# The last two units of a graph kernel multiplied one behind the other, and eight count pieces moved behind them

## The chip, the core and the metric

The kernel runs on one core of a Trainium2 chip. The metric is device microseconds (us) of one launch; the figure quoted is the median of several runs. The engines are named as in the profile: PE (TensorE matmul), PEld (its weight loads), DVE (VectorE), ACT (ScalarE), POOL (GpSimd) and SP (SyncE, which here only issues transfers).

## What is computed

Two graph layers over 6250 nodes of width 96 and 106250 edges, sorted by destination. Cut to its core, the reference is:

```python
# layer 0
h    = gelu(x @ W_pre + b_pre)
aggr = segment_sum(h[src] * edge_attr, dst)
x1   = x + aggr
y    = gelu(gelu(x1 @ W1 + b1) @ W2 + b2)
x    = layernorm(x + (x1 + y))
# layer 1
deg  = segment_sum(1, dst);  dinv = rsqrt(max(deg, 1))
t    = x @ W_lin.T + b_lin
agg  = segment_sum(t[src] * dinv[src] * dinv[dst], dst)
out  = layernorm(x + relu(agg + x @ W_root.T + b_root))
```

## The kernel before

**Layer 0 by units.** The edges are cut into 167 units of 5 tiles of 128 edges; the last unit (166) has 10 edges only. For each unit POOL gathers rows of `h` into `gath` (L910), DVE builds a one-hot matrix of the destinations (`hot`, L1322, for the last unit L1329), multiplies the gathered rows by the edge values into `msg` (`multiply`, L1346, for the last unit L1350), and PE sums the edges of a destination by 5 matmuls (10 instructions in the trace, the values being f32) into `seg` or `seg_odd` (`unit`, L1559). DVE then adds that bank to the running sums `sumT` (`add`, L1366). From unit 108 on (`AHEAD`) the one-hot and the product are made a unit ahead of the sums.

**The node stage by chunks.** As soon as all edges of a chunk of nodes are in, its layer 0 is finished (`step0`): 14 chunks (0 to 13) of 2 to 4 tiles of 128 nodes. For the last chunk it starts on DVE with `colsT` (L1139, needs every `add`). It goes through two matmuls with a gelu each (L1630, L1519), a layer norm on DVE, a transpose on PE (L1649), and the layer-1 products (L1519, L1657), and ends when DVE has written three bf16 parts of `t`, whose sum is `t`, into `early_late` (L1188 to L1194).

**Layer 1 by counts.** The sum of layer 1 is a product of `t` with a matrix that counts the edges between nodes; these counts were built earlier and lie in HBM. A *piece* is the product of one chunk's parts with the counts of a *span* of 250 destinations (25 spans): for a chunk of two tiles, 6 matmuls of 250 columns (`sum_piece`, L1615) into one of the banks `bank_q0`, `bank_q1` and `edges_ps`. DVE then adds the bank to `sumT` or `upper` (`dense`, L1468; L1462 joins two partial sums). The next piece in the same bank waits for that addition (`begin_run`).

**The last stage by sets.** 11 sets (0 to 10) of 5 blocks of 125 destinations each (the last two have 3 and 2) are finished in turn (`step1`): PE transposes the set's part of `sumT` into a bank (phase 0, `turn_set`, L1676), and adds what is missing of the counts straight into it (phases 1 and 2, `add_counts`, L1698): sets 0 to 4 still lack the last two chunks (60 matmuls, set 4: 54), sets 5 to 10 only the last (30). DVE then applies relu, adds the residual and takes the statistics (phase 3, L1214 to L1220), POOL works out mean and variance, ACT takes the root (phase 4, L1038), DVE the reciprocal and the shift (phase 5, L1238 and L1240), ACT normalizes (phase 6, L1043, 5 instructions) and SP stores the rows (phase 7). Pieces of chunk 12 are therefore made only for spans 12 to 24, those of sets 5 to 10.

**The order.** `schedule()` writes one list of items by hand-set rules, and every engine goes through that list and emits its own instructions for each item, in this order. For each of the last sets the list has phases 0 to 3 of set `c`, then phases 5 to 7 of set `c - 1`, then phase 4 of set `c`. `credit` sets how many pieces are put around a unit; what is left of them after the last unit comes before the last chunk's chain.

Of the kernel before, what the change touches and what calls it, by code (L numbers as in the profile page):

```python
# [63 lines left out]
AHEAD = 108  # L64
ZS = 5
# [106 lines left out]
def schedule():  # L172
# [68 lines left out]
    for u in range(ALL_UNITS):  # L241
# [14 lines left out]
        credit += CREDIT[u > built]  # L256
# [6 lines left out]
        for i in range(slots):  # L263
# [7 lines left out]
            if AHEAD <= u + 1 < ALL_UNITS:  # L271
                if i == 2:
                    order += [("add", g) for g in range(WIDE, GROUPS) if added[g] == u + 1]
                elif i == 3:
                    order.append(("hot", u + 1))
                elif i == 5:
                    order.append(("product", u + 1))
            if i < len(pairs):
                order.append(("pair", pairs[i]))
                for k in range(STORES):  # L280
                    if last_pair_of(k) == pairs[i]:
                        stored[k] = u + 1
# [10 lines left out]
    while open_run or pick(2 * ALL_UNITS, 1) is not None:  # L293
        next_piece(2 * ALL_UNITS, 1)
    flush(2 * ALL_UNITS)
# [5 lines left out]
    behind = {0: ((0, 0), (0, 1)), 1: ((0, 2),), 5: ((0, 3), (0, 4), (1, 0), (1, 1)), 12: ((1, 2),)}  # L301
    for p in phases_of(CUTS - 1):
        order.append(("step0", p, CUTS - 1))
        order.extend(("step1",) + step for step in behind.get(p, ()))
    done = [x[2] for x in order if x[0:2] == ("step1", 1)]
    for c in range(FINALS + 1):
        if c < FINALS:
            if c >= EAGER:
                step1(c, 0)
            elif c not in done:  # L310
                step1(c, 1)
            step1(c, 2, 3)
        if 1 <= c <= FINALS:
            step1(c - 1, 5, 6, 7)
        if c < FINALS:
            step1(c, 4)
# [3 lines left out]
def build(nc, x, xT_in, src, dst, first, tile_first, tile_rows, edge, edge_tail, W_pre, b_pre, W1, b1, W2, b2,  # L320
          WlinT, b_lin, WrootT, b_root, out):
    with ExitStack() as ctx:
# [257 lines left out]

        def bank_of(r):
            if r < one_bank:
                return 1
            return (r - one_bank) % 2 if r < two_banks else (r - two_banks) % 3
# [82 lines left out]
        def set_bank(c):  # L667
            return (bank_q[0], bank_q[1], edges_ps, seg, seg_odd, bank_a, bank_b)[c % 7]
# [832 lines left out]
        def _(pe):  # L1501
# [158 lines left out]
            def turn_set(n, c):  # L1660

                if n < FINALS:
                    hold(s_dense, len(runs))
# [6 lines left out]
                elif c >= 5:  # L1670
                    hold(s_t, n // FINALS * CUTS + CUTS)
                    hold(s_base, n // FINALS * CUTS + CUTS)
# [123 lines left out]
```

## Time and profile before

| | |
|---|---|
| median of 3 runs | 1137.09 us (1136.48 to 1138.6) |
| the profiled execution, its own time | 1129.96 us |
| its span, first to last instruction | 1128.2 us |
| PE, PEld busy | 83%, 71% of the span |
| POOL, DVE, ACT busy | 73%, 64%, 42% of the span |
| mean granted TensorE clock | 0.899 of 2.4 GHz |

The profiled execution is shorter than the runs of the table's first line, so differences are worked out inside that execution and then put onto the median. Busy shares are means over stages with different limits: POOL is busy until its last gather is issued at about 1073 us, and ACT is hardly used in the ten slices before the last one or two. What the change does must be read in the last 55 us.

### The profile page before, as it was taken

To read this page: it belongs to the slowest core of one execution; us is meant where nothing else is said; L and a number is where in the kernel's file an instruction comes from. 1 tells how busy PE (TensorE), PEld (TensorE's weight loads), DVE (VectorE), ACT (ScalarE), POOL (GpSimd) and SP (SyncE) were. 2 spreads that over 40 slices of the span, in tenths; PEclk is the share of its full clock that TensorE was granted. 3 is DMA by queue.
4 is the path that set the end of the run, shared out by engine and by line. 5 is a ranking of instruction groups with operands and counts; after the bars stand their busy time and mean duration, and the time that the engine had idled before them with its cause. 6 is when DMAs were issued, how large, how long until landed. Compare 5 with 4: busy or idle time off the path is not lost.

```text
span 1128.2 us, 21033 instructions
## 1 busy us (share of the span) xinstructions
PE 940.1 (83%) x7410; PEld 796.8 (71%) x7847; DVE 720.8 (64%) x1521; ACT 476.8 (42%) x893; POOL 828.2 (73%) x908
## 2 busy tenths in 40 slices
PE   5776677767777887888898889899999989799795
PEld 5754455444455775675677678899999979799685
DVE  8867788667777667656566666624336454546656
ACT  1356677665665566556465555500000010001106
POOL 7877777777777777777777777777777777777703
PEclk9988988787886999796699999999999989789998
DMA  9457877665666868777788899898999988677834
GB/s 289 108 147 234 269 227 259 196 217 171 234 211 205 260 217 273 238 254 237 247 263 249 262 316 300 258 298 257 264 269 294 265 236 237 186 200 183 215 82 103
DMA packets 185720, 260.27 MB, mean 231 GB/s; under 512 B 68650, under 2 KB 163882, under 8 KB 179018
## 3 DMA queue, kind: packets, MB, share of 16 engines
q1 hardware_dynamic: 158328, 215.61, 59.3%
q0 software_dynamic: 26992, 42.82, 15.9%
q8 instruction: 61, 1.00, 0.4%
q10 hardware_dynamic: 290, 0.44, 0.1%
q14 instruction: 49, 0.40, 0.1%
HBM read 173.15 MB, written 85.62 MB: 229 GB/s over the span
## 4 chain that ended last, share of the span: by engine, by line
PE 39%; POOL 31%; issue 12%; ACT 8%; DVE 6%; DMA 3%; DVEq 1%; SPq 1%; ACTq 0%
POOL gath L910 28%; PE bank_q L1615 21%; ACT counts_raw L1000 5%; PE seg_odd L1559 3%; PE edges_ps L1615 3%; PE seg L1559 3%; PE bank_q L1591 3%; PE bank_b L1591 2%; POOL gath L895 2%; DVE hots_raw L1444 2%; DMA gath<-table_h,srcs 2%; ACT stage L1043 1%; PE bank_a L1519 1%; DMA piece_raw<-counts_hbm 1%; DVE hots_raw L1442 1%
## 5 line engine op out<-in xcount | busy, mean ns | idle before, releaser
L910 POOL DMA_INDIRECT gath<-table_h,srcs x806 | 783.8, 972 | 245.5 <-issue 243.7
L1615 PE MATMUL bank_q<-piece_raw,early_late 128*96 128x250 bf16 x2805 | 338.3, 273 | 2.8 <-DVE early_late L1194 1.0
L1615 PEld LDWEIGHTS bank_q<-piece_raw,early_late 128*96 128x96 bf16 x2805 | 304.9, 124 | 2.7 <-DMA piece_raw<-counts_hbm 0.7
L1000 ACT CAST counts_raw<-bank_q 128x490 bf16<-128x490 f32 x300 | 185.3, 618 | 200.2 <-PE bank_q L1591 198.2
L1000 ACT CAST counts_raw<-bank_b 128x490 bf16<-128x490 f32 x300 | 186.1, 620 | 48.5 <-PE bank_b L1591 46.8
L1591 PE MATMUL bank_q<-hots_raw 128*128 128x245 bf16 x626 | 135.0, 300 | 79.7 <-ACT counts_raw L1000 56.7
L1444 DVE TENSOR_TENSOR hots_raw<-counters,kb 128x1960 bf16<-128x1960 bf16 (+1 forms) x157 | 182.2, 1161 | 0.0
L1591 PE MATMUL bank_b<-hots_raw 128*128 128x245 bf16 x624 | 134.9, 301 | 20.4 <-ACT counts_raw L1000 6.8
L1559 PE MATMUL seg_odd<-onehot,msg 128*97 128x64 f32 (+1 forms) x832 | 114.9, 295 | 26.1 <-DVE msg L1346 25.7
L1559 PEld LDWEIGHTS seg_odd<-onehot,msg 128*97 128x97 f32 x832 | 106.6, 196 | 32.7 <-DVE msg L1346 30.0
L1559 PE MATMUL seg<-onehot,msg 128*97 128x64 f32 (+1 forms) x830 | 109.9, 288 | 16.7 <-DVE msg L1346 16.4
L1591 PEld LDWEIGHTS bank_q<-hots_raw 128*128 128x128 bf16 x626 | 45.2, 102 | 109.9 <-ACT counts_raw L1000 100.6
L1442 DVE TENSOR_TENSOR hots_raw<-counters,kb 128x1024 bf16<-128x1024 bf16 (+1 forms) x157 | 106.5, 679 | 24.5 <-PE bank_b L1591 24.5
L1559 PEld LDWEIGHTS seg<-onehot,msg 128*97 128x97 f32 x830 | 102.0, 191 | 26.1 <-DVE msg L1346 24.1
L1012 ACT ACTIVATE y<-bank_a,b1c 96x512 f32<-96x512 f32 (+2 forms) x14 | 8.8, 629 | 243.4 <-PE bank_a L1630 243.3
L1591 PEld LDWEIGHTS bank_b<-hots_raw 128*128 128x128 bf16 x624 | 50.6, 104 | 75.7 <-ACT counts_raw L1000 67.5
L1322 DVE TENSOR_TENSOR onehot<-counters,rel 128x320 f32<-128x320 f32 (+1 forms) x166 | 101.6, 612 | 0.0
L1346 DVE TENSOR_TENSOR msg<-gath,edg 128x480 f32<-128x480 f32 x112 | 72.8, 650 | 38.3 <-DMA gath<-table_h,srcs 38.2
L1346 DVE TENSOR_TENSOR msg<-gath,edges_ps 128x480 f32<-128x480 f32 x54 | 35.2, 651 | 82.0 <-ACT edges_ps L1054 74.3
L1468 DVE TENSOR_TENSOR sumT<-sumT,bank_q 96x250 f32<-96x250 f32 x91 | 37.3, 410 | 74.0 <-PE bank_q L1615 70.5
L1615 PE MATMUL edges_ps<-piece_raw,early_late 128*96 128x250 bf16 x648 | 80.1, 274 | 2.3 <-DMA piece_raw<-counts_hbm 1.4
L1507 PEld LDWEIGHTS <-w_pre 97*128 97x128 bf16 x437 | 45.1, 110 | 45.8 <-DVE hots_raw L1444 24.9
(230 smaller groups left out, 791.5 us busy)
## 6 DMA issues: line engine op xcount, KB each, us to landing
counts_hbm<-counts_raw SPq DMA_DIRECT2D x50, 1531.2 KB
piece_raw<-counts_hbm SPq DMA_DIRECT2D x250, 250.0 KB
edg<-in_edge SPq DMA_DIRECT2D x166, 240.0 KB
gath<-table_h,srcs POOLq DMA_INDIRECT x806
piece_raw<-counts_hbm SPq DMA_DIRECT2D x38, 125.0 KB
piece_raw<-counts_hbm SPq DMA_DIRECT2D x25, 187.5 KB
counts_raw<-counts_hbm SPq DMA_DIRECT2D x4, 625.0 KB, 6.4
table_h<-stage SPq DMA_DIRECT2D x12, 192.0 KB, 5.5
```

The costliest lines, as they stand in the source:

```text
L895: pool.indirect_dma_start(gath[:, t, :], None, x, bass.IndirectOffsetOnAxis(ap=srcs[:, t:t + 1], axis=0)).then_inc(s_xrows[t // CT], 16)
L910: pool.indirect_dma_start(gath[0:k, u % GS * UT + j, :], None, table[0], bass.IndirectOffsetOnAxis(ap=srcs[0:k, t:t + 1], axis=0)).then_in ...
L1000: act.copy(counts[:, k % 2, :, i * WD:(i + 2) * WD].rearrange("p a (w n) -> p a w n", w=2), counted).then_inc(s_kept, 1)
L1322: dve.tensor_tensor(onehot[:, s, :, 0:w], iota_ps[:, 0:w].unsqueeze(1).to_broadcast([P, UT, w]), rel[:, u * UT:(u + 1) * UT].unsqueeze(2). ...
L1346: dve.tensor_tensor(msg[:, s, :, 0:D], gath[:, slot_tiles(u), :], edges, ALU.mult).then_inc(s_msg, 1)
L1442: dve.tensor_tensor(hot_b(j)[:, 0:n], iota_b.unsqueeze(1).to_broadcast([P, n, P, 2]), blocks.unsqueeze(2).to_broadcast([P, n, P, 2]), ALU. ...
L1444: dve.tensor_tensor(hot_k(j)[:, 0:n], iota_k.unsqueeze(1).to_broadcast([P, n, KC, 2]), keys.unsqueeze(2).to_broadcast([P, n, KC, 2]), ALU. ...
L1468: dve.tensor_tensor(total, total, run_sum, ALU.add).then_inc(s_dense, 1)
L1507: pe.ldweights(w_pre[:].bitcast(BF16)[:, 0:P])
L1559: last = pe.matmul(group_sum(g), msg[0:k, u % MS, j, :], onehot[0:k, u % MS, j, 0:reach(g)], start=(u == first_unit(g) and j == 0), stop=( ...
L1591: last = pe.matmul(pair_bank(m)[:, w * KC:(w + 1) * KC], hot_b(j)[:, i, :, w], hot_k(j)[:, i, :, w], start=True, stop=True)
L1615: mm = pe.matmul(sums(r)[0:D, 0:DN], parts[:, FINE[c] + i, part, :], rows, start=(first and i == 0 and part == 0), stop=(last and i == til ...
```

## The change

Three things change in `schedule()` and the functions that follow from it.

1. From unit 164 (`TOGETHER`) on, one-hot and product of units 165 and 166 come directly one behind the other, and no pieces are put around the sums of these units. Before that point 5 pieces of chunk 12 are made (spans 12 to 16) instead of 13.
2. The 8 pieces left (spans 17 to 24) come later: span 17 in the last chunk's chain, spans 18 to 20 ahead of set 2, 21 to 23 ahead of set 3, and 24 ahead of set 4. `fill` puts each piece's addition one piece later. From span 14 on pieces alternate between `bank_q0` and `bank_q1`, and `edges_ps` is not used for them.
3. The transposes of sets 2, 3 and 4 and the first half of the counts of set 2 leave the chain of the last chunk and stand with their sets; those of sets 0 and 1 move behind the chain's first two matmuls. The sets' banks are dealt out anew, and a set's transposes wait for the additions that they need (`dense_for`), no longer for all of them.

```diff
+TOGETHER = ALL_UNITS - 3
+CREDIT_LAST = 8.0
+BETWEEN = 3
...
-        credit += CREDIT[u > built]
+        credit = credit + CREDIT[u > built] if u < TOGETHER else CREDIT_LAST if u == TOGETHER else 0
...
-                elif i == 3:
+                if i == 3 and u <= TOGETHER:
                     order.append(("hot", u + 1))
-                elif i == 5:
+                elif i == 5 and u < TOGETHER:
                     order.append(("product", u + 1))
+                elif i == 4 and u == TOGETHER:
+                    order += [("product", u + 1), ("hot", u + 2), ("product", u + 2)]
...
-    while open_run or pick(2 * ALL_UNITS, 1) is not None:
-        next_piece(2 * ALL_UNITS, 1)
-    flush(2 * ALL_UNITS)
+
+    def left():
+        return open_run or pick(2 * ALL_UNITS, 1) is not None
+
+    def fill(count):
+        for _ in range(count):
+            while len(waiting) > (1 if left() else 0):
+                order.append(("dense", waiting.pop(0)[1]))
+            if left():
+                next_piece(2 * ALL_UNITS, 1)
...
-    behind = {0: ((0, 0), (0, 1)), 1: ((0, 2),), 5: ((0, 3), (0, 4), (1, 0), (1, 1)), 12: ((1, 2),)}
+    behind = {5: ((0, 0), (0, 1), (1, 0)), 12: ((1, 1),)}
+    fills = {5: 1}
     for p in phases_of(CUTS - 1):
         order.append(("step0", p, CUTS - 1))
         order.extend(("step1",) + step for step in behind.get(p, ()))
+        fill(fills.get(p, 0))
     done = [x[2] for x in order if x[0:2] == ("step1", 1)]
     for c in range(FINALS + 1):
         if c < FINALS:
-            if c >= EAGER:
+            if c >= EAGER - 1:
+                while left() or waiting:
+                    fill(1)
+            elif c >= 2:
+                fill(BETWEEN)
+            if c >= 2:
                 step1(c, 0)
-            elif c not in done:
+            if c < EAGER and c not in done:
                 step1(c, 1)
             step1(c, 2, 3)
...
-            return (r - one_bank) % 2 if r < two_banks else (r - two_banks) % 3
+            return (r - one_bank) % 2 if r < two_banks or r >= three_banks else (r - two_banks) % 3
...
-            return (bank_q[0], bank_q[1], edges_ps, seg, seg_odd, bank_a, bank_b)[c % 7]
+            return (seg, seg_odd, edges_ps, bank_a, bank_b, bank_q[0], bank_q[1])[c % 7]
+
+        def dense_for(c):
+
+            spans = range(SETS[c] // 2, (SETS[c + 1] + 1) // 2)
+            own = [r for r, v in enumerate(runs) if v[0] in spans]
+            here = [r for r in range(len(runs)) if set_bank(c) is sums(r)] if c >= 2 else []
+            return 1 + max(own + here)
...
-                    hold(s_dense, len(runs))
+                    hold(s_dense, dense_for(c))
...
-                elif c >= 5:
+                elif c in (3, 4):
```

On DVE, before, from the additions of spans 14 and 15 (behind the one-hot of unit 165) to the product of unit 166; `seg` and `seg_odd` rows at L1366 are the additions of a unit's sums:

```order
L1468 TENSOR_TENSOR sumT<-sumT,bank_q 96x250 x2
L1346 TENSOR_TENSOR msg<-gath,edg 128x5x96
L1468 TENSOR_TENSOR sumT<-sumT,edges_ps 96x250
L1468 TENSOR_TENSOR sumT<-sumT,bank_q 96x250 x2
L1468 TENSOR_TENSOR sumT<-sumT,edges_ps 96x250
L1468 TENSOR_TENSOR sumT<-sumT,bank_q 96x250 x2
L1355 TENSOR_LOAD base
L1355 ISA x2
L1366 ISA
L1366 TENSOR_TENSOR sumT<-sumT,seg 97x64
L1329 TENSOR_TENSOR onehot<-counters,rel 10x64
L1350 TENSOR_TENSOR msg<-gath,edg 10x96
```

On DVE, in the change, the same place, again from behind the one-hot of unit 165 (the lines are 29 higher: L1375 is the product, L1497 a piece's addition, L1395 a unit's):

```order
L1375 TENSOR_TENSOR msg<-gath,edg 128x5x96
L1358 TENSOR_TENSOR onehot<-counters,rel 10x64
L1379 TENSOR_TENSOR msg<-gath,edg 10x96
L1497 TENSOR_TENSOR sumT<-sumT,bank_q 96x250 x3
L1384 TENSOR_LOAD base
L1384 ISA x2
L1395 ISA
L1395 TENSOR_TENSOR sumT<-sumT,seg 97x64
L1384 TENSOR_LOAD base
L1384 ISA x2
L1395 ISA
L1395 TENSOR_TENSOR sumT<-sumT,seg_odd 97x64
```

Both products stand ahead of all additions, three additions of pieces are left there, and the two units' additions follow each other.

On PE, in the change, from the end of set 1's counts to set 2's (L1644 is a piece, L1705 a transpose of a set, L1727 its counts; the weight loads at L1536 are waits):

```order
L1727 MATMUL seg_odd<-early_late,counts_raw 128x96 x24
L1536 LDWEIGHTS w_pre
L1644 MATMUL bank_q0<-piece_raw,early_late 96x250 x6
L1536 LDWEIGHTS w_pre
L1644 MATMUL bank_q1<-piece_raw,early_late 96x250 x6
L1536 LDWEIGHTS w_pre
L1644 MATMUL bank_q0<-piece_raw,early_late 96x250 x6
L1536 LDWEIGHTS w_pre x3
L1705 MATMUL edges_ps<-ident,sumT 128x97 x5
L1727 MATMUL edges_ps<-early_late,counts_raw 128x96 x33
L1727 MATMUL edges_ps<-early_late,counts_raw 125x96 x3
L1727 MATMUL edges_ps<-early_late,counts_raw 128x96 x24
```

Before, the counts of sets 1, 2 and 3 followed each other there with nothing between, and set 2 had 30 matmuls left, not 60. Ahead of set 3 three more pieces stand in the same way, and one ahead of set 4.

On DVE, in the change, from the reciprocal and shift of set 0 (L1267, L1269) to the additions ahead of set 3 (L1243 to L1249 are the statistics of a set):

```order
L1267 RECIPROCAL inv<-inv 125x5
L1269 SCALAR_TENSOR_TENSOR shift<-mean,inv 125x5
L1497 TENSOR_TENSOR sumT<-sumT,bank_q 96x250 x2
L1243 TENSOR_SCALAR eps_degs<-edges_ps 125x5
L1244 SCALAR_TENSOR_TENSOR stage<-edges_ps,gath 125x480
L1249 BN_STATS bns<-stage 125x6 x5
L1267 RECIPROCAL inv<-inv 125x5
L1269 SCALAR_TENSOR_TENSOR shift<-mean,inv 125x5
L1497 TENSOR_TENSOR sumT<-sumT,bank_q 96x250 x3
```

Before, the rows of the sets are the same without those at L1497: a set's reciprocal and shift stand behind the statistics of the next set, before as now.

## Rows read from the trace of the kernel before

**Rows 1.** Chain that ended last, from 1072 us: start, us, engine, tile, line

```profile
1077.21 0.66 PE edges_ps L1615 x6
...
1094.87 0.37 DVE early_late L1194
1095.33 1.52 PE bank_q L1698 x30
...
1100.21 0.22 ACT inv L1038
...
1100.87 1.90 ACT stage L1043 x5
```

**Rows 2.** Timeline of DVE around the last two units: start, length, line

```profile
1076.01 0.48 DVE L1322 TENSOR_TENSOR onehot<-counters,rel 128x320 f32<-128x320 f32 x1
...
1077.68 0.65 DVE L1346 TENSOR_TENSOR msg<-gath,edg 128x480 f32<-128x480 f32 x1
1078.25 0.41 DVE L1468 TENSOR_TENSOR sumT<-sumT,edges_ps 96x250 f32<-96x250 f32 x1
...
1081.31 0.41 DVE L1468 TENSOR_TENSOR sumT<-sumT,bank_q 96x250 f32<-96x250 f32 x1 [0.20 <-DVE sumT L1468]
1082.26 0.22 DVE L1366 TENSOR_TENSOR sumT<-sumT,seg 97x64 f32 x1 [0.55 <-DVE sumT L1468]
...
1082.71 0.41 DVE L1468 TENSOR_TENSOR sumT<-sumT,edges_ps 96x250 f32<-96x250 f32 x1
...
1085.10 0.22 DVE L1366 TENSOR_TENSOR sumT<-sumT,seg_odd 97x64 f32 x1 [0.53 <-DVE upper L1468]
1085.35 0.43 DVE L1139 TENSOR_TENSOR colsT<-sumT,xTc 97x256 f32<-97x256 f32 x1
```

**Rows 3.** Timelines of POOL and of DVE: a last gather and its product

```profile
1051.84 0.94 POOL L910 DMA_INDIRECT gath<-table_h,srcs  x1 [0.30 <-issue]
...
1071.99 0.89 POOL L910 DMA_INDIRECT gath<-table_h,srcs  x1 [0.30 <-issue]
...
1056.18 0.66 DVE L1346 TENSOR_TENSOR msg<-gath,edg 128x480 f32<-128x480 f32 x1 [0.52 <-DMA gath<-table_h,srcs]
```

**Rows 4.** Timeline of PE in the last chunk's chain

```profile
1085.46 1.15 PE L1676 MATMUL bank_q<-ident,sumT 97*128 97x97 f32 x10 [1.28 <-DVE sumT L1366]
1086.45 0.67 PE L1630 MATMUL bank_a<-colsT,w 96*96 96x256 f32 x2
...
1091.91 0.46 PE L1649 MATMUL bank_b<-ident,xr 128*97 128x128 f32 x2
```

**Rows 5.** Timelines of DVE and ACT: one of the sets

```profile
1100.75 0.16 DVE L1214 TENSOR_SCALAR eps_degs<-edges_ps 125x5 f32<-125x5 f32 x1
...
1101.52 0.90 DVE L1220 BATCH_NORM_STATS2 bns<-stage 125x6 f32<-125x96 f32 x5
1102.90 0.19 DVE L1238 RECIPROCAL inv<-inv 125x5 f32<-125x5 f32 x1 [0.49 <-ACT inv L1038]
...
1103.33 1.90 ACT L1043 ACTIVATE stage<-stage,shift,inv 125x96 f32<-125x96 f32 x5 [0.46 <-DVE shift L1240]
```

**Rows 6.** Timeline of PE: counts and transposes of sets 3 to 5

```profile
1099.33 2.78 PE L1698 MATMUL seg<-early_late,counts_raw 128*128 128x96 bf16 x60
1101.94 2.52 PE L1698 MATMUL seg_odd<-early_late,hots_raw 128*128 128x96 bf16 x54
1104.47 0.64 PE L1676 MATMUL bank_a<-ident,sumT 97*128 97x97 f32 x5
1104.94 1.50 PE L1698 MATMUL bank_a<-early_late,hots_raw 128*128 128x96 bf16 x30
```

**Rows 7.** Windows: length, busy time (instructions) by engine, PEclk, DMA share, GB/s

```profile
1060.00:1064.00 4.00, 2.62 (x21) 2.33 (x24) 1.61 (x5) 0.86 (x3) 3.09 (x4) 1.00 0.82 200
1064.00:1068.00 4.00, 1.03 (x10) 0.89 (x10) 3.58 (x18) 1.52 (x3) 3.03 (x4) 1.00 0.76 180
1068.00:1072.00 4.00, 2.51 (x8) 1.65 (x9) 2.96 (x11) 1.66 (x2) 2.83 (x4) 0.55 0.53 145
```

More of the change, by code:

```diff
@@ L579, in build @@
             x[2] == r and order.index(("piece", q)) < sums_at(last_copied + 1) for q, x in enumerate(pieces)))
+        three_banks = min(x[2] for q, x in enumerate(pieces)
+                          if order.index(("piece", q)) > order.index(("sums", TOGETHER)))
         def bank_of(r):
```

## The prediction

> **What bounds the kernel now.** I read the page's 40 slices first: until about 1073 us POOL issues gathers almost without a break, and the chain that ended last follows them. The change touches nothing before 1076 us, so I took the chain of waits from 1072 us on, and then the timelines of PE, DVE and ACT beside it. Three stretches follow one another there.
>
> First DVE: from the one-hot of unit 165 at 1076.01 to `colsT` at 1085.35 it goes through piece additions, one each 0.61 us (1078.25 to 1081.31 is five of them), and the two units' additions at its end [rows 2]. Second the chain of the last chunk, in which PE, ACT and DVE wait for one another, until DVE's last row at 1094.87 releases PE at 1095.33 [rows 1]. I call the moment when set 0's last counts start U; before, U = 1095.33. Third the sets: ACT normalizes a set in 1.90 us and starts the next one 2.46 us after the last (1100.87, 1103.33) [rows 1, 5]. PE is well ahead of ACT there: it ends set 3's counts at 1104.47 [rows 6], and ACT's pace puts that set at 1100.87 + 3 x 2.46 = 1108.25.
>
> **The change, first part: U comes earlier.** Only the order changes; pieces, matmuls and additions are the same in number. The walk is on the clock of the profiled execution. The product of unit 165 can start 0.4 after its one-hot, at 1076.4, and leaves DVE 0.57 later (1077.68 to 1078.25) [rows 2]. Are its rows there? In the trace unit 162's last gather is issued at 1051.84, and its product, which did wait for it, starts 4.34 later; the very last gather is issued at 1071.99, so at the same distance it is usable at 1076.3, and unit 165's are older [rows 3]. The trace bounds this only weakly: the product started at 1077.68 without waiting, so the rows could come up to 1.3 us later than I take. The small one-hot and product follow; with one unit's addition they take 0.45 (1082.26 to 1082.71), without it some 0.3, so the first addition starts at 1077.3 and the second at 1077.9. Span 16's piece is now in the first one's bank, so PE begins it at 1077.3 + 0.41 + 0.1 = 1077.8; a piece takes 0.66 [rows 1], and its addition starts at 1078.6. The 0.1 is what lies between a DVE row's end and the PE row that it releases (1094.87 + 0.37 to 1095.33) [rows 1]. Unit 165's addition comes 0.95 after the last piece's (1081.31 to 1082.26), at 1079.5; unit 166's 0.22 + 0.53 later, at 1080.3, and `colsT` 0.25 after it [rows 2]: 1080.5 in place of 1085.35, a gain of 4.8.
>
> In the chain, PE's transposes of sets 0 and 1 took 1085.46 to 1086.45, ahead of the first matmul, which thus came 1.10 after `colsT` began [rows 2, 4]. With them behind, it can come 0.43 + 0.1 after: another 0.6. Does the piece put in the chain cost anything? The first matmul to the transpose of `xr` took 5.46 (1086.45 to 1091.91) [rows 4], all of it a chain through ACT and DVE; inside it PE now has two transposes of a set (0.47 each), 30 count matmuls (1.50), a piece (0.66) and the chain's own matmuls, under 1.5: less than 4.7 [rows 1, 6]. It is hidden; uncovered it would be 0.66. So U becomes 1095.3 - 4.8 - 0.6 = 1089.9: **5.4 earlier**, 4.1 if the gather is as late as the trace allows. What SP issues is the same too: one piece load now stands behind the three `edg` loads of sets 8 to 10, and is wanted 20 us later. POOL's queue is unchanged.
>
> **Second part: the sets start late.** Sets 0 and 1 are finished on PE as before, at U + 1.5 and U + 2.8, and set 0's shift leaves DVE at U + 5.4, where set 2's statistics began before (1100.75) [rows 5]. What follows on PE up to set 4 is 7 pieces at 0.66, three transposes at 0.47, and 60, 60 and 54 counts at 2.61, 2.61 and 2.53 (1099.33 to 1101.94 to 1104.47) [rows 1, 6]. But PE can't run through it. The pieces have two banks, so span 19 waits for span 17's addition, and that stands on DVE behind set 0's shift, which waits for POOL and ACT. The shift of set 1, which ACT wants next, stands in its turn behind set 2's statistics. It becomes a ring, once per set:
>
> - Set 2: addition of 17 at U + 5.4, span 19 from U + 5.9, span 20 after it to U + 7.2, transposes to 7.7, counts to 10.3; statistics 1.67 (1100.75 to 1101.52 + 0.90), then reciprocal and shift 0.43 (1102.90 to 1103.33) [rows 5]: ACT starts set 1 at U + 12.5. Before: 1103.33, U + 8.0. Late by 4.5.
> - Set 3: addition of 19 at U + 12.4, span 21 from 12.9, 22 to 14.2, 23 to 14.9, transposes and counts to 18.0, statistics and shift: ACT starts set 2 at U + 20.1. Before U + 10.5. Late by 9.6.
> - Set 4: addition of 22 at U + 20.0, span 24 from 20.5 to 21.2, transposes and counts to 24.2 (the last two additions lie beside them): ACT starts set 3 at U + 26.4. Before U + 12.9. Late by 13.5.
>
> From set 5 on PE needs 0.47 + 1.50 a set [rows 6], less than ACT's 2.46, and no set can fall further back, but nothing is caught up: ACT is the slower engine. So the sets end 13.5 later after U. The sum is 13.5 - 5.4 = **+8.1**, in round figures +8.0: 1138.0 for the profiled execution's 1129.96. The runs' median stands 7.1 above that execution; the same difference on it gives 1137.09 + 8.0 = 1145.1.
>
> Two costs in this the trace doesn't show. One is the wait of PE for an addition between sets: from nothing (second rival) to the 2.4 or so per round above; I take the whole, since the order's rows show the two banks in turn and DVE's place for the additions. The other is the clock that PE is granted while it waits like that. It is 1.00 through 1060 to 1064 with PE busy 2.62 of 4.00 us; after 1.03 of 4.00 the next stretch has 0.55 [rows 7], so 1.2 GHz for most of it. In the ring PE works 4.4, 5.1 and 3.7 us and waits about 2.4 between, nearer the first of these; I take full clock. At half all the time those 13.2 us would double.
>
> On this the Trainium skill speaks against the change: "TensorE: Matmul & The Clock Gate", section "A second HAM failure mode: psum-queue depth-cycling", says that a kernel which goes round through PSUM banks can leave PE idle between groups of matmuls often enough that its clock swings between the two levels. By that rule the sum would be that of the third rival; by the row of 1060 to 1064, where bursts alternate with short waits, it stays at +8.0.
>
> **The rivals.** *The sets hide it (faster).* If PE's work for a set stayed under ACT's 2.46, only the 5.4 would count: 1131.7. For it: ACT sets the pace now, and PE is 3.8 ahead of it at set 3. Against: a round now holds 4.4 to 5.1 of PE work; two pieces with transposes and 60 counts already make 4.4, past that point. *The additions don't hold PE up (no change).* If all bank waits lay under other work, PE would end set 4 at U + 2.8 + 4.6 + 1.4 + 7.8 = 16.6, statistics and shift 2.2, ACT's set 3 at 18.8 in place of 12.9: 5.9 - 5.4, or 1137.6. Against: PE would be done with span 18 at U + 3.5, and DVE's order gives the addition that it needs next only behind set 0's shift, 2.4 later. *The clock falls (slower still).* With PE at half clock through half of its work in the ring, +6.6: 1151.7; through all of it 1158.3. For it: the fall after 1064; against: PE's share of time in the ring is some 60%. *The change doesn't do what it says* I rule out: the order's rows show it.
>
> **How the numbers follow.** Chances: the sum 0.71; hidden by the sets 0.06; additions that don't hold up 0.08; a falling clock 0.15. The sum's own range is 1141 to 1149: the gather takes back up to 1.3, and the lags that I took from single rows enter the ring some 15 times, at 0.1 to 0.2 each. To leave out no more than 2 in 10, the range runs from 1138.5, near the second rival, to 1153, which takes in the milder clock cases: what is left out is the first rival, most of the second, and the clock at its worst. A measurement of this kernel tells about 0.2% (2.3 us) from no change. Faster is the first rival, 0.06; the same the second, 0.08; slower the sum and the clock, 0.86.
>
> **What would show it.** In the changed kernel's profile `colsT` should start near 1080.5 and set 0's last counts near 1089.9 if the gathers run as before. ACT's normalizing of sets 1, 2 and 3 should start 7, 7.6 and 6.3 after the set before it, then 2.46 again, and before each of them PE should wait some 2.4 for a DVE row at L1497. I am wrong if ACT keeps 2.46 throughout, if PE's pieces follow one another between sets without a wait, or if the granted clock falls below 1.00 while the sets are made.

## The result, and the profile after

The changed kernel takes 1147.88 us (median of 6 runs, 1146.83 to 1148.57), the kernel before 1136.66 beside it: a ratio of 1.0105, 95% interval 1.009 to 1.012, and 11.2 us between the medians. Its profiled execution has 1148.12 us and a span of 1146.3, against 1128.2 [rows 1 to 7 are of that execution].

Of those 18.1 us of span, 3.8 are there before the change begins: the one-hot of unit 165 starts at 1079.78 in place of 1076.01. In the twelve profiles of the changed kernel and of those made from it below, which are alike up to that row, it starts anywhere from 1075.5 to 1080.4, so this is scatter between executions, and from here on I count from that row, called H. U is, as in the prediction, the start of set 0's last counts.

The timeline of DVE in the changed kernel:

```profile
1079.78 0.48 DVE L1351 TENSOR_TENSOR onehot<-counters,rel 128x320 f32<-128x320 f32 x1
1080.18 0.65 DVE L1375 TENSOR_TENSOR msg<-gath,edg 128x480 f32<-128x480 f32 x1
...
1084.67 0.42 DVE L1168 TENSOR_TENSOR colsT<-sumT,xTc 97x256 f32<-97x256 f32 x1
```

`colsT` comes at H + 4.89, before at H + 9.34 [rows 2]. The product starts 0.40 after its one-hot and has no wait in its row: the gathered rows were there. This part went as forecast (H + 4.5). Then PE in the chain of the last chunk:

```profile
1085.15 0.67 PE L1659 MATMUL bank_a<-colsT,w 96*96 96x256 f32 x2 [1.63 <-DVE colsT L1168]
...
1087.38 1.07 PE L1705 MATMUL seg<-ident,sumT 97*128 97x97 f32 x5
1088.27 1.07 PE L1705 MATMUL seg_odd<-ident,sumT 97*128 97x97 f32 x5
1089.14 2.62 PE L1727 MATMUL seg<-early_late,counts_raw 128*128 128x96 bf16 x30
1091.57 1.49 PE L1644 MATMUL bank_q<-piece_raw,early_late 128*96 128x250 bf16 x6
1092.85 0.48 PE L1678 MATMUL bank_b<-ident,xr 128*97 128x128 f32 x2
...
1096.28 1.50 PE L1727 MATMUL seg<-early_late,counts_raw 128*128 128x96 bf16 x30
```

What PE does between 1087 and 1092.5 takes nearly twice the time that it takes elsewhere: 30 counts 2.62 (the last row here has 1.50 for as many), a piece 1.49 (0.85 at 1119.01, shown below). DVE has `xr` ready at 1091.05:

```profile
1090.48 0.57 DVE L1205 TENSOR_SCALAR xr<-stage,mean,inv 128x96 f32<-128x96 f32 x2 [0.37 <-ACT xr L1053]
```

So the transpose of `xr` at 1092.85 waits behind the piece, and U is H + 16.50 in place of H + 19.32 [rows 1]. The lead is 2.8, where 5.4 was forecast. Then the sets, PE with its waits and ACT's normalizing of sets 0 to 3:

```profile
1102.32 1.87 PE L1644 MATMUL bank_q<-piece_raw,early_late 128*96 128x250 bf16 x12 [2.51 <-DVE sumT L1497]
...
1104.83 3.65 PE L1727 MATMUL edges_ps<-early_late,counts_raw 128*128 128x96 bf16 x60
1110.98 2.33 PE L1644 MATMUL bank_q<-piece_raw,early_late 128*96 128x250 bf16 x18 [2.50 <-DVE sumT L1497]
...
1113.73 2.78 PE L1727 MATMUL bank_a<-early_late,counts_raw 128*128 128x96 bf16 x60
1119.01 0.85 PE L1644 MATMUL bank_q<-piece_raw,early_late 128*96 128x250 bf16 x6 [2.50 <-DVE sumT L1497]
...
1120.26 4.12 PE L1727 MATMUL bank_b<-early_late,hots_raw 128*128 128x96 bf16 x54
```

```profile
1101.83 1.90 ACT L1072 ACTIVATE stage<-stage,shift,inv 125x96 f32<-125x96 f32 x5 [0.46 <-DVE shift L1269]
1110.52 1.90 ACT L1072 ACTIVATE stage<-stage,shift,inv 125x96 f32<-125x96 f32 x5 [6.69 <-DVE shift L1269]
1118.54 1.90 ACT L1072 ACTIVATE stage<-stage,shift,inv 125x96 f32<-125x96 f32 x5 [6.03 <-DVE shift L1269]
1126.42 1.90 ACT L1072 ACTIVATE stage<-stage,shift,inv 125x96 f32<-125x96 f32 x5 [5.88 <-DVE shift L1269]
```

This is the ring: once per set PE waits 2.5 us for a piece's addition (L1497), and ACT waits some 6 for the next shift. ACT starts set 3 at U + 30.14; before it was U + 12.9 [rows 5], so the sets are 17.2 late, where 13.5 was forecast; behind it ACT is back at its 2.47 per set. 17.2 - 2.8 = 14.4, which with the 3.8 of scatter is the 18.1 of the span, to 0.1. The windows of the same stretch (length, busy us and instructions of PE, PEld, DVE, ACT, POOL, then the granted clock, DMA share and GB/s) show why 30 counts took 2.62 (1.50 elsewhere), 60 took 3.65 (2.78) and 54 took 4.12 (2.52 before [rows 6]):

```profile
1084.00:1086.00 2.00, 0.84 (x4) 0.53 (x4) 0.65 (x2) 0.14 (x1) 0.00 (x0) 1.00 0.36 100
1086.00:1088.00 2.00, 1.61 (x8) 1.62 (x12) 0.42 (x2) 0.72 (x3) 0.00 (x0) 0.55 0.73 184
1088.00:1090.00 2.00, 2.00 (x19) 1.99 (x21) 1.77 (x12) 1.22 (x1) 0.00 (x0) 0.50 1.09 277
...
1100.00:1102.00 2.00, 0.00 (x0) 0.00 (x0) 1.56 (x9) 0.38 (x2) 1.65 (x10) 1.00 0.33 91
1102.00:1104.00 2.00, 1.68 (x13) 1.71 (x18) 0.64 (x2) 1.83 (x6) 0.58 (x3) 0.82 0.34 94
1104.00:1106.00 2.00, 2.00 (x21) 1.99 (x22) 0.00 (x0) 0.00 (x0) 0.00 (x0) 0.50 0.52 120
...
1112.00:1114.00 2.00, 2.00 (x23) 1.79 (x28) 0.38 (x1) 0.51 (x3) 0.00 (x0) 1.00 0.30 71
1114.00:1116.00 2.00, 2.00 (x50) 2.00 (x47) 0.00 (x0) 0.00 (x0) 0.00 (x0) 1.00 0.20 49
...
1120.00:1122.00 2.00, 2.00 (x28) 2.00 (x27) 0.38 (x1) 0.54 (x3) 0.00 (x0) 0.58 0.33 74
```

PE's clock fell to 0.50 (1.2 GHz; a window that holds a fall or a rise shows a value between) after the wait at the chain's head and after the first and the third wait of the ring; after the second it stayed at 1.00.

So two things are to be tested: that the ring is the price (theory 1, "ring theory" in the expectations; rivals: the pieces' PE work itself, the order of the products, SP's loads), and that what went beyond the forecast is the clock (theory 2, "clock theory"; rival: DVE hides it).

### The profile page after: what moved, and what is told of

The parts are those of the page before. It is cut to its first block, busy times and chain, and to the rows that moved or that the text cites. A ratio compares the mean times of both kernels' runs of the same rounds, so it can differ in the third digit from the quotient of the medians.

```text
span 1146.3 us, 21033 instructions
## 1 busy us (share of the span) xinstructions
PE 940.4 (82%) x7410; PEld 795.2 (69%) x7847; DVE 721.3 (63%) x1521; ACT 477.4 (42%) x893; POOL 831.8 (73%) x908
## 4 chain that ended last, share of the span: by engine, by line
POOL 34%; PE 31%; issue 13%; DVE 9%; ACT 8%; DMA 4%; DVEq 1%; SPq 0%; ACTq 0%
POOL gath L939 32%; PE bank_q L1644 16%; ACT counts_raw L1029 5%; PE bank_q L1620 2%; PE bank_b L1620 2%; PE seg L1588 2%; PE seg_odd L1588 2%; DMA gath<-table_h,srcs 2%; DVE hots_raw L1473 2%; PE edges_ps L1644 1%; PE bank_a L1548 1%; POOL gath L924 1%; ACT stage L1072 1%; DVE hots_raw L1471 1%; DVE msg L1375 1%
## 5 line engine op out<-in xcount | busy, mean ns | idle before, releaser
L1644 PE MATMUL bank_q<-piece_raw,early_late 128*96 128x250 bf16 x2823 | 341.4, 273 | 13.7 <-DVE sumT L1497 11.3
L1644 PEld LDWEIGHTS bank_q<-piece_raw,early_late 128*96 128x96 bf16 x2823 | 306.2, 124 | 1.9 <-issue 0.5
L1588 PE MATMUL seg_odd<-onehot,msg 128*97 128x64 f32 (+1 forms) x832 | 110.6, 288 | 27.5 <-DVE msg L1375 26.9
L1588 PEld LDWEIGHTS seg_odd<-onehot,msg 128*97 128x97 f32 x832 | 102.3, 190 | 35.4 <-DVE msg L1375 32.9
L1375 DVE TENSOR_TENSOR msg<-gath,edg 128x480 f32<-128x480 f32 x112 | 72.9, 651 | 54.5 <-DMA gath<-table_h,srcs 54.4
L1536 PEld LDWEIGHTS <-w_pre 97*128 97x128 bf16 x437 | 44.8, 109 | 59.7 <-DVE hots_raw L1473 29.5
L1497 DVE TENSOR_TENSOR sumT<-sumT,bank_q 96x250 f32<-96x250 f32 x94 | 38.6, 410 | 72.1 <-PE bank_q L1644 69.2
L1375 DVE TENSOR_TENSOR msg<-gath,edges_ps 128x480 f32<-128x480 f32 x54 | 35.2, 652 | 74.5 <-ACT edges_ps L1083 74.2
L1644 PE MATMUL edges_ps<-piece_raw,early_late 128*96 128x250 bf16 x630 | 78.0, 274 | 1.5 <-DMA piece_raw<-counts_hbm 1.5
```

The source lines that it names most:

```text
L1375: dve.tensor_tensor(msg[:, s, :, 0:D], gath[:, slot_tiles(u), :], edges, ALU.mult).then_inc(s_msg, 1)
L1497: dve.tensor_tensor(total, total, run_sum, ALU.add).then_inc(s_dense, 1)
L1536: pe.ldweights(w_pre[:].bitcast(BF16)[:, 0:P])
L1588: last = pe.matmul(group_sum(g), msg[0:k, u % MS, j, :], onehot[0:k, u % MS, j, 0:reach(g)], start=(u == first_unit(g) and j == 0), stop=( ...
L1644: mm = pe.matmul(sums(r)[0:D, 0:DN], parts[:, FINE[c] + i, part, :], rows, start=(first and i == 0 and part == 0), stop=(last and i == til ...
```

## The experiments

Ratios, with 95% intervals, are to the kernel before in runs on the same chip, where its median was 1131.6 to 1132.0 us; differences in us are between the medians. The ratio is not the quotient of these two medians; taken as us it differs from their difference by up to 1.6.

**Without the last eight pieces.** The kernel leaves out the pieces of spans 17 to 24 and their additions. In `left()`:

```diff
-        return open_run or pick(2 * ALL_UNITS, 1) is not None
+        return False
```

> As changed, but the last pieces of spans 17 to 24 and their additions are left out altogether, so the output lacks their rows: the change's lead alone, without its price. Ring theory: colsT as in the changed kernel (4.9 after the one-hot of unit 165), no wait between sets but ACT's own 2.46, so 3.7 us below before if the chain of the last chunk runs at full clock, about 1 below if PE's clock falls in it all the same (it then falls without the piece, for the gap alone). Rival (the late sets come from another place than the pieces: the transposes that now stand behind the chain's first matmul, or SP's loads): 6 or more over before even without the pieces.

Measured: 1128.7 us, ratio 0.9971 (0.9958 to 0.9985), 2.9 us under before. `colsT` at H + 5.39, U at H + 14.94 (lead 4.4), although the clock fell to 0.50 in the chain here too; the expectation had only about 1 under for that case, so without the piece the fall costs the chain little. PE waits for no addition between sets; ACT starts set 3 at U + 14.29, so 1.4 late, since sets 2 and 3 now take PE 3.25 each. 1.4 - 4.4 = -3.0. The lead is real, and its price lies with the pieces behind it.

**All pieces ahead of the chain.** Ahead of the chain's loop:

```diff
+    while left() or waiting:
+        fill(1)
     for p in phases_of(CUTS - 1):
```

> The two products stay right behind one another, but all eight last pieces with their additions stand ahead of the last chunk's chain, none in it and none between the sets. Ring theory (the time is lost where PE waits for additions between the sets): the ring is gone and ACT starts a set every 2.5 to 3.1 us from set 1 on, with no wait of PE for L1497 before sets 2 to 4; colsT comes 8 x 0.61 = 4.9 later than in the changed kernel, so the lead is given back, and sets 2 to 4 at 0.47 + 2.61 = 3.08 of PE each cost at most 1.9. Sum: 0 to 1.5 us over the kernel before. Rival (the products' order or the gathers behind them cost the time): it stays 8 or more over before, and colsT comes late although the pieces are the same.

Measured: 1139.11, ratio 1.0052 (1.0033 to 1.0072), 7.5 over before, where 0 to 1.5 was expected: a miss, and near the rival's 8, with `colsT` late as the rival has it. Between the sets it is as theory 1 says (ACT 2.49, 3.26, 3.0, then 2.46). Of the loss 4.4 lies ahead of the chain; SP's queue and PE there:

```profile
1083.92 3.60 SPq L824 DMA_DIRECT2D edg<-counts_hbm  x3
1087.63 0.40 SPq L808 DMA_DIRECT2D piece_raw<-counts_hbm  x1
```

```profile
1092.34 0.85 PE L1646 MATMUL bank_q<-piece_raw,early_late 128*96 128x250 bf16 x6 [3.05 <-DMA piece_raw<-counts_hbm]
```

The order of items is also the order of SP's queue: the last piece's load stood behind the loads of the last three sets' counts, and PE waited 3.05 us for it; `colsT` came at H + 13.75. That is a fault of my edit, not of the change, so it was mended:

```diff
-    order += [("load", c) for c in range(FINALS) if c not in LOADED]
...
+    while left() or waiting:
+        fill(1)
+    order += [("load", c) for c in range(FINALS) if c not in LOADED]
     for p in phases_of(CUTS - 1):
```

> As e1_front, with all eight pieces and additions ahead of the last chunk's chain, but their loads are issued ahead of those of the last three sets' counts; in e1_front the last piece's rows landed some 5 us late, since its load stood behind three of 128 rows by five on SP's queue, and PE waited 3 for them. Ring theory: without that wait the time is that of before, from 1 under to 1.5 over. Rival (the products right behind one another cost something themselves, or the pieces ahead of the chain are short of a bank): still 4 to 6 over before.

Measured: 1133.78, ratio 1.0028 (1.0013 to 1.0042), 1.8 over before. The DMA wait is gone and so is the ring; `colsT` is at H + 10.48, 1.1 later than before: the pieces now go round two banks, and PE's last six take 4.59, 0.77 each, where they came every 0.65 in three banks before. U is at H + 19.83, 0.5 later than before, and ACT 1.4 late as without the pieces: 1.9 by the walk, and the time is a little over the expected 1.5. The order of the products is no cost in itself, and without pieces between the sets there is no ring.

**Additions at once behind their pieces.** The sets take five banks, so that `bank_q0` and `bank_q1` are free for pieces; two pieces go into the chain and two ahead of each of sets 2 to 4, with the additions right behind:

```diff
+BETWEEN = 2
...
+    fills = {0: 1, 5: 1}
...
+        if p == 10:
+            flush(3 * ALL_UNITS)
+        if fills.get(p, 0):
+            next_piece(2 * ALL_UNITS, 1)
...
+                for _ in range(BETWEEN):
+                    if left():
+                        next_piece(2 * ALL_UNITS, 1)
+                flush(3 * ALL_UNITS)
...
+            return (seg, seg_odd, edges_ps, bank_a, bank_b)[c % 5]
...
+                if c >= 5:
+                    hold(s_f, n - 4)
```

> The pieces stay behind the chain, but two go into it and two stand before each of sets 2 to 4 with their additions at once behind them on DVE's order; the sets go round five banks in place of seven, so that no piece waits for an addition that stands behind a shift. Ring theory: the waits of about 2.5 us for L1497 before sets 2 to 4 are gone, ACT starts sets 1, 2, 3 some 9.4, 13.8 and 18.1 after set 0's last counts start (5.2 late in place of 17.2), and the time is that of before within 2 us, as in the record's second rival. Clock theory: with the waits gone the granted clock stays at 1.00 between the sets. Rival (the pieces' PE work itself is the price, not the waits): 8 or more over before, with ACT still 6 or more us per round.

Measured: 1133.37, ratio 1.0012 (0.9997 to 1.0027), 1.7 over before. ACT starts sets 1, 2 and 3 at U + 9.31, 13.83 and 18.09, the expected 9.4, 13.8 and 18.1:

```profile
1098.47 1.90 ACT L1075 ACTIVATE stage<-stage,shift,inv 125x96 f32<-125x96 f32 x5 [0.46 <-DVE shift L1272]
1102.23 1.90 ACT L1075 ACTIVATE stage<-stage,shift,inv 125x96 f32<-125x96 f32 x5 [1.76 <-DVE shift L1272]
1106.75 1.90 ACT L1075 ACTIVATE stage<-stage,shift,inv 125x96 f32<-125x96 f32 x5 [2.52 <-DVE shift L1272]
1111.01 1.90 ACT L1075 ACTIVATE stage<-stage,shift,inv 125x96 f32<-125x96 f32 x5 [2.26 <-DVE shift L1272]
```

PE waits for no addition between sets, and between 1092 and 1118 every 2 us window has the clock at 1.00 (in the chain it fell to 0.50 here too). Lead 3.95, late 5.2: 1.2. Six of the eight pieces still stand between sets 1 and 4, but without the waits, and the falls of the clock behind them, 12 of the 17 us are gone. Of the 5.2 that are left 1.4 are there without any piece, so some 3.8 are the pieces' PE work: the waits are most of the price, the work a smaller part. This is the prediction's second rival, built: it was not what the change does, but its number was near.

**The clock.** First the piece of the chain put where PE waits for `colsT`:

```diff
-    fills = {5: 1}
+    fills = {0: 1}
```

> As changed, but span 17's piece goes to the chain's head, where PE waits for colsT, in place of behind its sixth step; the sets' ring is left as it is. Clock theory of the chain (half of the forecast lead was lost since PE's long wait at the chain's head lowered its clock, and the piece then stood uncovered): the granted clock stays at 1.00 into the chain, set 0's last counts come 1.5 to 2.8 earlier after the one-hot of unit 165 (13.7 to 15 in place of 16.5), and the whole is about 2 below the changed kernel, 9 over before. Rival (the clock does not answer to this gap, and the lead is short for the transposes' place): set 0's last counts stay at 16 to 16.5 after it and the time is that of the changed kernel within 1 us.

Measured: 1145.33, ratio 1.0121 (1.0098 to 1.0144): 13.7 over before, no better than the changed kernel's ratio. U is at H + 14.97, in the expected range; but the changed kernel itself has 15.00 in its second profile below, so this gain can't be put down to the move. The clock fell all the same, only later: to 0.87 and 0.50 in the windows from 1090 on, after PE had 0.60 us of work in 2.00 and waited 1.23 for `xr` (the kernel with the loads put right waits 1.23 there too, and its clock stays at 1.00). In the ring it fell in one round (0.63, 0.51), and ACT's set 3 came at U + 29.0. Inconclusive, for the time and for the chain.

Then PE was kept multiplying through those waits, with nothing moved:

```diff
+            def warm(c, count):
...
+                for _ in range(count):
+                    pe.matmul(set_bank(c)[0:D, 0:2 * D], parts[:, 0, 0, :],
+                              parts[:, 0, 1:3, :].rearrange("p h d -> p (h d)"), start=True, stop=True)
...
+                if first and c == CUTS - 2 and e in (19, 21, 24):
+                    warm({19: 2, 21: 3, 24: 4}[e], WARM)
...
+                    if c == CUTS - 1 and n < CUTS:
+                        warm(2, 14)
```

> As changed, with nothing moved, but PE multiplies early rows into a bank whose next use starts afresh while it would stand idle: 14 short matmuls before the last chunk's first one, 24 before each of the three waits of about 2.5 us between sets. Their results are never read. Clock theory (what went beyond the forecast is PE at 1.2 GHz after its waits): the granted clock stays at 1.00 in the chain and between the sets, set 0's last counts start about 14 after the one-hot of unit 165 in place of 16.5, ACT starts set 3 about 26.4 after those in place of 30.1, and the time is that of the forecast sum, 8 over before (7 to 9.5). Rival (PE's half clock hides behind DVE, and the extra lies in the waits themselves): the time stays 11 over before, with ACT's set 3 at 30 after set 0's last counts. Rival (the added matmuls themselves delay): the waits for L1497 give way to later pieces, and it is 12 or more over before.

Measured: 1142.92 in four runs, ratio 1.0105 (1.0085 to 1.0124), 10.9 over before. In its profile theory 2 holds: U at H + 14.26, ACT's set 3 at U + 26.97, the clock at 1.00 in every window from 1080 until the last counts. The time did not follow: 10.9 is outside the expected 7 to 9.5, and the ratio is the changed kernel's own 1.0105, which was taken apart from it, beside 1136.66 for the kernel before. So both once more, side by side on one chip:

> The changed kernel itself, on the chip of the next run, for the cost of the clock in the time and not only in one profile. Clock theory: 11 to 13 over before, with the granted clock below 1.00 in some of its rounds, and 2 to 5 more than the next run.

> e7_warm again, the changed kernel with PE kept multiplying in its waits, beside the changed kernel on one chip. Its profile had the clock at 1.00 throughout, set 0's last counts at 14.3 and ACT's set 3 at 27.0 after those, which is 9 over before by the walk, but its time was 10.9 over in four runs, no less than the changed kernel's. Clock theory: with more runs 8 to 10 over before, 2 to 5 less than the changed kernel. Rival (in most executions the changed kernel's clock holds well enough, or the fall hides behind DVE): within 1 of the changed kernel.

Measured: the changed kernel 1145.17, ratio 1.0131 (1.0111 to 1.0151), 13.4 over before (11 to 13 expected); with PE kept busy 1141.3, ratio 1.0093 (1.0073 to 1.0113), 9.6 over (8 to 10 expected): 3.9 us less with 86 matmuls more. Every run of the first (1143.91 to 1147.91) is longer than every run of the second (1138.66 to 1143.77), but the two ratios' intervals still touch, and the first pair, taken apart, showed no difference in the ratio. PE's rounds in the second, where what is left of each wait stands at the end of the row, behind its transpose of `xr` in the chain, and ACT:

```profile
1090.12 0.46 PE L1694 MATMUL bank_b<-ident,xr 128*97 128x128 f32 x2 [0.54 <-DVE xr L1206]
...
1096.89 2.14 PE L1644 MATMUL edges_ps<-early_late 128*96 128x192 bf16 x24
1099.56 1.49 PE L1658 MATMUL bank_q<-piece_raw,early_late 128*96 128x250 bf16 x12 [0.53 <-DVE sumT L1498]
...
1106.66 2.33 PE L1658 MATMUL bank_q<-piece_raw,early_late 128*96 128x250 bf16 x18 [0.44 <-DVE sumT L1498]
...
1114.69 0.84 PE L1658 MATMUL bank_q<-piece_raw,early_late 128*96 128x250 bf16 x6 [0.44 <-DVE sumT L1498]
```

```profile
1099.08 1.90 ACT L1073 ACTIVATE stage<-stage,shift,inv 125x96 f32<-125x96 f32 x5 [0.46 <-DVE shift L1270]
1106.19 1.90 ACT L1073 ACTIVATE stage<-stage,shift,inv 125x96 f32<-125x96 f32 x5 [5.12 <-DVE shift L1270]
1114.22 1.90 ACT L1073 ACTIVATE stage<-stage,shift,inv 125x96 f32<-125x96 f32 x5 [6.03 <-DVE shift L1270]
1120.50 1.90 ACT L1073 ACTIVATE stage<-stage,shift,inv 125x96 f32<-125x96 f32 x5 [4.29 <-DVE shift L1270]
```

ACT's intervals are 7.11, 8.03 and 6.28 (forecast 7, 7.6, 6.3). The changed kernel's repeat, its piece in the chain, U, and two windows of its first round:

```profile
1089.61 0.85 PE L1644 MATMUL bank_q<-piece_raw,early_late 128*96 128x250 bf16 x6
1090.29 0.38 PE L1678 MATMUL bank_b<-ident,xr 128*97 128x128 f32 x2
...
1093.63 1.50 PE L1727 MATMUL seg<-early_late,counts_raw 128*128 128x96 bf16 x30
```

```profile
1098.00:1100.00 2.00, 0.33 (x2) 0.38 (x4) 1.39 (x7) 1.03 (x4) 1.67 (x10) 0.82 0.36 98
1100.00:1102.00 2.00, 2.00 (x12) 1.94 (x12) 0.18 (x1) 1.17 (x4) 0.00 (x0) 0.50 0.22 61
```

Its intervals are 8.52, 9.50 and 6.28: this time the clock fell in the first two rounds and held in the third. It fell in the chain too (0.50 in 1086 to 1088), but was back for the piece, which kept the transpose of `xr` for only 0.7 after its operand was ready at 1089.59. U is at H + 15.00, a lead of 4.3; the first profile's 2.8 is thus one execution's, not the kernel's.

**Pieces where PE has time.** Last, the lead without the price. From the kernel with five banks, two pieces at the chain's head and one ahead of each of sets 4 to 9; set 2's transposes go back into the chain:

```diff
-BETWEEN = 2
+BETWEEN = 1
...
-    behind = {5: ((0, 0), (0, 1), (1, 0)), 12: ((1, 1),)}
+    behind = {5: ((0, 0), (0, 1), (0, 2), (1, 0)), 12: ((1, 1),)}
-    fills = {0: 1, 5: 1}
+    fills = {0: 2}
...
-            if c >= 2:
+            if c >= 4:
                 for _ in range(BETWEEN):
```

> As e6_late, but only two sets get their first counts in the chain, as in the changed kernel (set 2 is only turned there), and the six pieces stand before sets 4 to 9. PE then has 3.25 per set for sets 2 to 4 (as in e2_skip, where ACT lost 1.4) and one piece more before set 4 (0.9 with its gaps): late 2.3, lead 4.4, so about 2 below before (0 to 3 below). Against e6_late it tells what the third set's counts in the chain are worth: 1.3 to 2.3 by these numbers; nothing if the chain is lengthened by them as much as the ring is shortened.

Measured: 1128.86, ratio 0.9966 (0.9947 to 0.9986), 3.1 under before, with all the work done. U at H + 14.46, ACT's set 8 at U + 27.22 (before 25.23): 2.0 late, 4.9 ahead. The clock is at 1.00 from 1078 on until the counts are done.

One step further, with a third set's counts in the chain, and the pieces a set later:

```diff
-    behind = {5: ((0, 0), (0, 1), (0, 2), (1, 0)), 12: ((1, 1),)}
+    behind = {5: ((0, 0), (0, 1), (0, 2), (1, 0), (1, 1)), 12: ((1, 2),)}
...
-            if c >= 4:
+            if c >= 5:
...
-            spans = range(SETS[c] // 2, (SETS[c + 1] + 1) // 2)
+            spans = range(SETS[c] // 2, (SETS[c + 1] + 1) // 2 + (c == 7))
```

> The lead without the ring: as e3_nowait with five banks and each addition at once behind its piece, but two pieces stand at the chain's head, where PE waits for colsT, and the other six one before each of sets 5 to 10, where PE is 3 ahead of ACT; sets 0 to 2 get their first counts in the chain as in the kernel before. Ring theory: nothing delays ACT's 2.46 per set, set 0's last counts start 14 to 15 after the one-hot of unit 165 (19.3 before), so the time is 2 to 4.5 below before, at least that of e2_skip, which left the pieces out. If PE's clock falls in the chain all the same, 60 counts there take 4 in place of 2.7 and some 2 of it are lost: 0 to 2 below. Rival (pieces between sets cost ACT their PE time wherever they stand): 1 or more over before.

Measured: 1135.37, ratio 1.0028 (1.0011 to 1.0045), 3.4 *over* before, where 2 to 4.5 under was expected: a miss. U at H + 14.63, and ACT keeps 2.45 to 2.46 up to set 6; then the ring is back. PE's transposes of sets 8, 9 and 10 (rows of one timeline):

```profile
1115.88 0.64 PE L1708 MATMUL bank_a<-ident,sumT 97*128 97x97 f32 x5 [2.14 <-DVE sumT L1500]
...
1120.85 0.47 PE L1708 MATMUL bank_b<-ident,sumT 97*128 97x97 f32 x3 [2.32 <-DVE sumT L1500]
...
1125.36 0.42 PE L1708 MATMUL seg<-ident,sumT 97*128 97x97 f32 x1 [1.48 <-DVE upper L1500]
```

Set 8 needs the sums of the piece made in its own round, and DVE has that addition behind the shift of the set before last: 4.6, 4.9 and 5.0 between ACT's starts there. With the pieces back at sets 4 to 9, each addition is due a round before PE wants it; the chain stays as in the diff above:

> e4_spread with the first counts of three sets in the chain, as in e6_late and in the kernel before; the pieces stay one before each of sets 4 to 9, so that each addition is done a set before PE wants it. Ring theory: e6_late lost its lead at sets 8 to 10 alone, where PE waited 2.14, 2.32 and 1.48 for an addition of the same round that DVE had behind a shift; one round earlier these waits are gone, and ACT keeps 2.46 to 2.6 through all sets, as it did up to set 6 there. Set 0's last counts 14.6 after the one-hot of unit 165 in place of 19.3, so 4 to 5 below before, and some 2 below e4_spread, whose ACT lost 1.5 at sets 2 and 3. Rival (a PE full to the brim between sets delays DVE's or ACT's rows in another way): not below e4_spread.

Measured: 1127.19, ratio 0.9965 (0.9951 to 0.998), 4.5 under before. ACT's sets 2 to 8:

```profile
1101.12 1.90 ACT L1075 ACTIVATE stage<-stage,shift,inv 125x96 f32<-125x96 f32 x5 [0.46 <-DVE shift L1272]
1103.73 1.90 ACT L1075 ACTIVATE stage<-stage,shift,inv 125x96 f32<-125x96 f32 x5 [0.61 <-DVE shift L1272]
...
1116.60 1.90 ACT L1075 ACTIVATE stage<-stage,shift,inv 125x96 f32<-125x96 f32 x5 [0.56 <-DVE shift L1272]
```

The ring is gone: set 8 is 0.7 late against U (1090.67). That is 1.3 better than the version with two sets' counts. But U was at H + 15.17 here, 0.7 later than there: 0.3 of it lies ahead of `colsT` (H + 5.43 in place of 5.10), 0.4 in the chain, as in the kernel with the pieces a set later. So some 0.9 of the 2 us expected between the two is left by the profiles, and in the time nothing sure: 4.5 against 3.1 under by the medians, but their ratios are the same.

## Why the prediction was right in kind and short in size

- **U earlier by 5.4: the part up to `colsT` held** (H + 4.89, forecast 4.5), and the gathers were there in time. From `colsT` to U 9.4 was forecast; it is 9.36 in both profiles with PE kept busy, 11.61 in the changed kernel's first profile and 10.10 in its second. So the lead is 2.8 and 4.3 there, and 5.1 and 4.8 with PE kept busy.
- **The piece in the chain costs nothing: wrong at half clock only.** It was uncovered where the clock had fallen (the transpose of `xr` came 1.8 after its operand was ready, 0.7 in the second profile); at full clock PE had 0.54 us to spare behind it.
- **The ring: right.** Its place, its waits (2.50, forecast about 2.4) and its order are as forecast. At full clock it is 14.1 late, forecast 13.5.
- **The step that was mis-sized is "I take full clock".** The row at 1060 to 1064 [rows 7] did not stand for a PE that waits 2.5 us with nothing at all to do: PE's longest wait in that row was 1.40 (it ends at 1060.98), and the one ahead of the stretch with 0.55 was 3.09 (it ends at 1068.11), so neither stood for a wait of 2.5:

```profile
1060.98 0.85 PE L1615 MATMUL edges_ps<-piece_raw,early_late 128*96 128x250 bf16 x6 [1.40 <-DMA piece_raw<-counts_hbm]
...
1068.11 0.49 PE L1649 MATMUL bank_b<-ident,xr 128*97 128x128 f32 x2 [3.09 <-DVE xr L1176]
```

The clock fell in 5 of 9 such rounds in three profiles of this ring, and in none of 6 where the waits were filled. It costs 3.9 us in the time of the one pair on one chip (13.4 against 9.6). In the changed kernel's two profiles it costs 2.2 and 0.7 in the chain and 3.2 and 2.9 in the ring. By the prediction's own sign (the granted clock below 1.00 while the sets are made) it is wrong in this term. So the third rival came about in part; priced at +6.6 for half of the ring's work, it was put too high, and the sum too low by about what the clock cost.
- On this the Trainium skill had the direction: "TensorE: Matmul & The Clock Gate", section "A second HAM failure mode: psum-queue depth-cycling", has a PE that goes round its PSUM banks idle between groups of matmuls often enough for its clock to swing. The windows above agree (1.00, 0.50, 1.00, then 0.58).
- **The sets hide it: not in this kernel**, but the first rival's -5.4 is what the last versions come near to, with 3.1 and 4.5 under before, once no addition stands between PE and its next piece.
- **No wait for additions: not in this kernel either**; built on purpose it gave 1.7 over before, near the rival's +0.5, though with other parts: late by 5.2 and ahead by 3.95, where the rival has 5.9 and 5.4.
- Of the 11.2 us the sum named 8.0. With the clock held, ring and lead come to 9.0 and 9.3 net by the profiles (14.1 - 5.1 and 14.1 - 4.8), and the time to 10.9 and 9.6. No two errors cancel in the forecast: the ring was put 0.6 too short, the lead 0.3 to 0.6 too long, and the clock at nothing. What is left open is which waits bring the clock down and which don't, and why H scatters over 5 us.

## What to carry to other kernels

Work moved off a critical head into a later pipeline is paid by the engine queue that it hands over to: follow the hand-over (here DVE's addition behind a shift) once round the loop before counting busy time. Put each hand-over a full round ahead of the one who needs it and directly behind its producer: with the same eight pieces the kernel was 11 to 13 us slower or 3 to 4.5 faster, by their order and banks. Where an engine's idle time lowers its clock, count a wait more than once; and remember that moving an item in one order list also moves its loads.

## What the runs showed of the hardware that was not expected

- Waits of PE of equal length (2.50 to 2.52 us) were followed by a clock of 0.50 to 0.56 in a 2 us window in five rounds and by 1.00 in four, in executions of nearly one program. With useless matmuls in the waits it stayed at 1.00 in all six rounds of two profiles, and the kernel was 3.9 us faster in the one comparison on one chip.
- Kernels alike up to row H reached it between 1075.5 and 1080.4 us; one profile's span can mislead by that much, where the distance from H to the end, against before's, came within 2 us of the timed difference in all but one (14.3 against 11.2, the changed kernel's first).
